# Letting the first of two diagonal LSTM chains run ahead while the second half of the images loads

### What does this kernel compute?

```python
i_s = einsum('oi,bihw->bohw', w_is, skew(gn(x))) + b_is
def step(carry, ist):                      # 127 steps, one for each diagonal
    h, c = carry
    h_shift = pad(h, one row)[:, :, :-1]
    gates = ist + w_ss[:, :, 0] @ h_shift + w_ss[:, :, 1] @ h + b_ss
    o, f, ig = sigmoid(gates[:, :3*C]);  g = tanh(gates[:, 3*C:])
    c_new = f * c + ig * g
    h_new = o * tanh(c_new)
out = x + unskew(hs)
```

### Which lines change?

`LEAD` goes from 1 to 11: chain 0 makes its steps 0 to 10 while the images of chain 1 are read, and the pieces of their statistics are spread over those eleven units on VectorE, ScalarE and TensorE. From step 52 of chain 0 on, chain 1 makes two steps for each one of chain 0, until the distance is 1 again. ScalarE takes images 4, 9, 11, 12 and 14 (four of the second half). It now makes one pass over an image, the sum of squares about a shift estimated from 64 columns, while TensorE makes the column sums by float32 matmuls with an identity. The first store and the fourth load of chain 0 are issued ahead of the load of image 14. A sigmoid is issued early, and the waits of the input products for free PSUM are now one for each gate.

```diff
-LEAD = 1
+LEAD = 11
+CATCH_UP = 52
+SAMPLE = 64
-SCALAR_STATS = (4, 9, 12)
+SCALAR_STATS = (4, 9, 11, 12, 14)
+EARLY = {14: 0}
...
 def plan_units():
-    units = [(0, t) for t in range(LEAD)]
-    for t in range(STEPS - LEAD):
-        units += [(1, t), (0, t + LEAD)]
-    return units + [(1, t) for t in range(STEPS - LEAD, STEPS)]
+    units, t = [(0, t) for t in range(LEAD)], 0
+    for ahead in range(LEAD, STEPS):
+        for _ in range(2 if ahead >= CATCH_UP and ahead - t > 1 else 1):
+            units.append((1, t))
+            t += 1
+        units.append((0, ahead))
+    return units + [(1, t) for t in range(t, STEPS)]
+def twice(u):
+    return u > LEAD and UNITS[u][0] == UNITS[u - 1][0] and u + 1 < len(UNITS) and UNITS[u + 1][0] != UNITS[u][0]
...
 # sync
-            for m in range(B, NB):
-                load_image(m)
+            for m in range(B, NB + 1):
+                if m in EARLY:
+                    store(0, EARLY[m])
+                    load(0, EARLY[m] + XBUF)
+                if m < NB:
+                    load_image(m)
...
 # vector, in the loop over the units
                 cell_update(u, c, t)
+                if u > 0 and UNITS[u - 1][0] == c:
+                    add_x(c, t - 1)
                 if share:
                     normalise_first(c, k + 1, *share)
+                elif u < LEAD:
+                    late_chunks(1)
...
-                if u + 1 == LEAD:
-                    for n in range(early, early + late):
-                        chunk_stats(n)
+                if u < LEAD:
+                    late_chunks(late * (u + 1) // LEAD - taken[0])
...
 # scalar
+            def squares_piece(number, part):
...
+                if part == 0:
+                    act.wait_ge(s_sums, sums_ready(nc.scalar.activation(
+                        junk(part, SAMPLE), image_ap(m, 0, SAMPLE), ACT.Identity, scale=-1.0 / SAMPLE,
+                        accum_out=shift_of)))
+                junk_used.append(sums_ready(nc.scalar.activation(
+                    junk(part, size), image_ap(m, part * size, size), ACT.Square, bias=shift_of,
+                    accum_out=squares[:, number, part:part + 1])))
...
+            nc.scalar.activation(early_sigmoid[:], down[:, 0:1], ACT.Sigmoid)
...
-                if u + 1 == LEAD:
-                    for n in range(early, early + late):
+                if u < LEAD:
+                    for n in range(early + late * u // LEAD, early + late * (u + 1) // LEAD):
                         stats_piece(n)
...
 # tensor
+            def column_sums(n):
...
+                last = nc.tensor.matmul(banks[1][number % 3][:, 0:SUB], ident32[:], image_ap(m, part * SUB, SUB),
+                                        start=part == 0, stop=part + 1 == CHUNKS)
...
-                input_products(c, t)
+                if u == 0 or not twice(u - 1):
+                    input_products(c, t)
+                if twice(u):
+                    input_products(*UNITS[u + 1])
                 if t > 0:
                     state_products(u, c, t)
+                if u < LEAD:
+                    for n in range(early + late * u // LEAD, early + late * (u + 1) // LEAD):
+                        column_sums(n)
```

More of the change, by code:

```diff
@@ L173, in diagonal_lstm_program @@
         half = sb("half", [P, B], F32)
-        sums = sb("sums", [P, 2, HALVES], F32)
-        minus_mean = sb("minus_mean", [P, 1], F32)
+        early_sigmoid = sb("early_sigmoid", [P, 1], F32)
+        ident32 = sb("ident32", [P, P], F32)
+        minus_shift = sb("minus_shift", [P, len(SCALAR_STATS)], F32)
+        squares = sb("squares", [P, len(SCALAR_STATS), HALVES], F32)
+        power2 = sb("power2", [P, len(SCALAR_STATS), 2], F32)
         moments = sb("moments", [P, NB, 2], F32)
@@ L203, in diagonal_lstm_program @@
         s_moments = sem("moments_of_image_ready")
+        s_ident = sem("identity_ready")
+        s_columns = sem("column_sums_ready")
         s_sums = sem("scalar_sums_ready")
@@ L222, in diagonal_lstm_program @@
         s_fig = sem("gates_f_i_g")
+        s_read_f = sem("gate_sum_f_read")
+        s_read_i = sem("gate_sum_i_read")
         s_read = sem("gate_sums_read")
@@ L302, in _ @@
                 k, i = place(t)
-                if i + 1 == BLOCKS[k][1]:
+                if i + 1 == BLOCKS[k][1] and not (c == 0 and k in EARLY.values()):
                     store(c, k)
@@ L314, in _ @@
             centred = [0] * CH
+            added = [0] * CH
             def link(ins):
@@ L492, in add_x @@
                 nc.vector.tensor_tensor(out, out, h, ALU.add).then_inc(s_out[c], 1)
+                added[c] += 1
             def start(c):
@@ L506, in _, with late_chunks @@
             late = CHUNKS * len(VECTOR_STATS) - early
+            def late_chunks(count):
+                for n in range(early + taken[0], early + taken[0] + count):
+                    chunk_stats(n)
+                taken[0] += count
+            taken = [0]
             for n in range(CHUNKS):
@@ L520, in _ @@
                 cell_update(u, c, t)
+                if u > 0 and UNITS[u - 1][0] == c:
+                    add_x(c, t - 1)
                 if share:
                     normalise_first(c, k + 1, *share)
+                elif u < LEAD:
+                    late_chunks(1)
+                if u > 0 and UNITS[u - 1][0] == c:
+                    dve.wait_ge(s_out[c], added[c])
                 h_high(u, c, t)
@@ L527, in _ @@
                         split_low(before, kb + 1, *share_at(kb, ib))
-                if u > 0:
+                if u > 0 and UNITS[u - 1][0] != c:
                     add_x(*UNITS[u - 1])
@@ L580, in gates_large @@
                                                 scale=down[:, 0:1])
+                    if g == F:
+                        last.then_inc(s_read_f, 1)
+                    if g == I:
+                        last.then_inc(s_read_i, 1)
                     if g == GT:
@@ L588, in tanh_cell, with sums_ready @@
                 nc.scalar.activation(cell_g[:, c, 1, a:a + n], cell_g[:, c, 0, a:a + n], ACT.Tanh).then_inc(s_tc, 1)
-            def link(ins):
-                summed.append(summed[-1] + 1)
+            def sums_ready(ins):
+                summed[0] += 1
                 ins.then_inc(s_sums, 1)
-                act.wait_ge(s_sums, summed[-1])
-            def stats_piece(n):
[L598 to L607, removed]
-                else:
[L609 to L623, removed]
@@ L625, in _, with junk @@
-            summed = [0] * HALVES
+                return summed[0]
+            def junk(part, size):
+                if len(junk_used) >= HALVES:
+                    act.wait_ge(s_sums, junk_used[-HALVES])
+                return x_lo[:, 1, part, 0:size]
+            def squares_piece(number, part):
+                m = SCALAR_STATS[number]
+                j, size = m % STAGES, H * W // HALVES
+                for piece in range(part * PIECES // HALVES, (part + 1) * PIECES // HALVES):
+                    act.wait_ge(s_stage[j][piece], 16 * (m // STAGES + 1))
+                shift_of = minus_shift[:, number:number + 1]
+                if part == 0:
[5 more added lines that the diff above has]
+                    accum_out=squares[:, number, part:part + 1])))
@@ new lines, in moments_piece @@
+            def moments_piece(number):
+                m = SCALAR_STATS[number]
+                mean_of, second = moments[:, m, 0:1], power2[:, number, 0:1]
+                act.wait_ge(s_columns, number + 1)
+                mean_at = sums_ready(nc.scalar.activation(
+                    junk(0, SUB), banks[1][number % 3][:, 0:SUB], ACT.Identity, scale=1.0 / (H * W), accum_out=mean_of))
+                act.wait_ge(s_sums, junk_used[-1])
+                junk_used.append(mean_at)
+                nc.scalar.activation(squares[:, number, :], squares[:, number, :], ACT.Identity, scale=1.0 / (H * W),
+                                     accum_out=second).then_inc(s_stage_read[m % STAGES], CHUNKS)
+                act.wait_ge(s_sums, mean_at)
+                square_at = sums_ready(nc.scalar.activation(
+                    power2[:, number, 1:2], mean_of, ACT.Square, bias=minus_shift[:, number:number + 1]))
+                act.wait_ge(s_sums, square_at)
+                nc.scalar.activation(moments[:, m, 1:2], power2[:, number, 1:2], ACT.Identity, scale=-1.0,
+                                     bias=second).then_inc(s_act_moments, 1)
@@ L626, in _ @@
+            def stats_piece(n):
+                number, part = divmod(n, HALVES + 1)
+                if part < HALVES:
+                    squares_piece(number, part)
+                else:
+                    moments_piece(number)
+            summed = [0]
+            junk_used = []
             normed = [0] * CH
             act.wait_ge(s_scales, 1)
+            nc.scalar.activation(early_sigmoid[:], down[:, 0:1], ACT.Sigmoid)
             nc.scalar.activation(w_split[:, 0], w_nat[:], ACT.Identity, scale=up[:, 0:1])
```

(42 more changed lines are left out.)

### What does the profiler show before the change?

One profiled execution on the slowest core, in us unless ns is written; L12 is line 12 of the kernel. 1 busy time (PEld: TensorE's weight loads), 2 busy tenths in 40 slices (PEclk: granted clock), 3 DMA queues, 4 the chain that ended last, 5 costly groups with the idle time before them and its releaser, 6 DMA issues.

```text
span 1155.4 us, 23270 instructions
## 1 busy us (share of the span) xinstructions
PE 1048.5 (91%) x9468; PEld 737.2 (64%) x9468; DVE 956.8 (83%) x2354; ACT 727.3 (63%) x1395; POOL 13.7 (1%) x13
## 2 busy tenths in 40 slices
PE   1006899999999999999999999999999999999997
PEld 1005899998776655555444444555566677899996
DVE  8697889988988887979696878687877877888887
ACT  2363568887766665656564656565666777788654
POOL 3000000000000000000000000000000000000000
PEclk9999999999999999999999999999999999999998
DMA  9991213221123031221302021203021122112110
GB/s 366 412 413 52 76 56 87 95 85 51 72 106 114 1 123 59 75 102 36 118 19 105 32 77 56 96 28 115 1 105 63 35 87 79 69 50 63 43 57 31
DMA packets 28475, 107.18 MB, mean 93 GB/s; under 512 B 4048, under 2 KB 6736, under 8 KB 27344
## 3 DMA queue, kind: packets, MB, share of 16 engines
q1 hardware_dynamic: 28368, 105.69, 25.2%
HBM read 70.06 MB, written 35.62 MB: 91 GB/s over the span
## 4 chain that ended last, share of the span: by engine, by line
PE 77%; DVE 13%; issue 5%; ACT 3%; DMA 2%; SPq 0%; POOLq 0%; POOL 0%; DVEq 0%
PE gate L745 34%; PE gate L731 25%; PE gate L749 8%; PE gate L751 8%; DVE h_hi L463 2%; ACT cell_g L588 2%; DVE stats L331 2%; DVE fio L450 1%; DVE cell_g L452 1%; DVE h_lo L474 1%; DMA stage<-in_x 1%; DVE h_out L468 1%; DVE x_lo L424 1%; DVE x_raw L492 1%; ACT x_norm L558 1%
## 5 line engine op out<-in xcount | busy, mean ns | idle before, releaser
L745 PE MATMUL gate<-h_hi,w_t 128*128 128x17 f16 (+62 forms) x4032 | 548.7, 275 | 9.5 <-DVE h_hi L463 4.4
L579 ACT ACTIVATE fio<-gate,bias,down 128x192 f32<-128x192 f32 (+53 forms) x510 | 305.6, 633 | 240.9 <-PE gate L751 238.6
L745 PEld LDWEIGHTS gate<-h_hi,w_t 128*128 128x128 f16 x4032 | 322.0, 98 | 150.0 <-DVE h_hi L463 10.0
L731 PE MATMUL gate<-x_hi,w_t 128*128 128x8 f16 (+31 forms) x2032 | 357.5, 273 | 0.0
L731 PE MATMUL gate<-x_lo,w_t 128*128 128x8 f16 (+31 forms) x1016 | 267.3, 273 | 0.0
L450 DVE TENSOR_TENSOR fio<-fio,cell_g 128x18 f32<-128x18 f32 (+63 forms) x254 | 176.5, 695 | 91.6 <-ACT cell_g L579 85.4
L749 PE MATMUL gate<-h_lo,w_t 128*128 128x17 f16 (+62 forms) x1008 | 243.3, 275 | 2.3 <-DVE h_lo L476 1.3
L751 PE MATMUL gate<-h_lo,w_t 128*128 128x17 f16 (+62 forms) x1008 | 243.1, 275 | 0.0
L731 PEld LDWEIGHTS gate<-x_hi,w_t 128*128 128x128 f16 x2032 | 177.3, 98 | 66.9
L463 DVE TENSOR_TENSOR h_hi<-fio,cell_g 128x9 f16<-128x9 f32 (+63 forms) x254 | 108.9, 429 | 78.1 <-ACT cell_g L588 74.3
L545 ACT CAST x_hi<-x_norm 128x192 f16<-128x192 f32 (+23 forms) x174 | 125.2, 719 | 61.5 <-DVE x_norm L408 45.5
(11 more groups left out here) (68 smaller groups left out, 391.4 us busy)
## 6 DMA issues: line engine op xcount, KB each, us to landing
stage<-in_x SPq DMA_DIRECT2D x48, 512.0 KB, 12.2
x_raw<-in_x SPq DMA_DIRECT2D x16, 512.0 KB, 14.8
x_raw<-in_x_diag SPq DMA_DIRECT2D x4, 1024.0 KB, 4.9
out_diag<-x_raw SPq DMA_DIRECT2D x4, 1024.0 KB, 3.8
x_raw<-in_x_diag SPq DMA_DIRECT2D x4, 960.0 KB, 4.6
out_diag<-x_raw SPq DMA_DIRECT2D x4, 960.0 KB, 3.7
x_raw<-in_x_diag SPq DMA_DIRECT2D x4, 896.0 KB, 4.5
out_diag<-x_raw SPq DMA_DIRECT2D x4, 896.0 KB, 3.5
```

The costliest lines, as they stand in the source:

```text
L579: last = nc.scalar.activation(out, banks[c][g][:, 0:n], func, bias=bias[:, g:g + 1], scale=down[:, 0:1])
L731: last = nc.tensor.matmul(out[g][:, 0:m], w_t[:, l, g, IS, :], moving, start=not small(t) and number == 0, stop=t == 0 and number == 2, sk ...
L745: nc.tensor.matmul(out[g], w_t[:, l, g, part, :], h_hi[:, c, a + shift:a + shift + n], start=False, stop=False, skip_group_check=True)
```

### How fast was the old version?

| what | before |
|---|---|
| median of 3 runs | 1157.11 us |
| profiled execution | 1157.2 us |
| span of its trace | 1155.4 us |
| TensorE (PE) busy | 1048.5 us (91%) |
| VectorE (DVE) busy | 956.8 us (83%) |
| ScalarE (ACT) busy | 727.3 us (63%) |
| mean granted TensorE clock | 0.997 of full |
| chain that ended last, by engine | PE 77%, DVE 13%, issue 5%, ACT 3%, DMA 2% |

### What did the forecast say?

TensorE was taken to bound the kernel after the loading stretch, whose length was put at VectorE's work. 1157.1 - 16.7 + 5 + 2 = 1147.4, stated as 1148 us, between 1141 and 1157, with 0.80 for faster.

### What happened to the run time?

About level: a run takes 0.19% less time than it did.

The kernel takes 1154.48 us, the median of 13 runs (1153.33 to 1157.12), beside 1156.88 us of the kernel before (13 runs, 1156.33 to 1157.44). The ratio is 0.9981 with a 95% interval of 0.9972 to 0.9990: 2.4 us faster.

The account below looks back on a forecast made before the run.

Parts of the forecast that it names:

- The units taken out behind the start: Ten units of chain 0 leave the stretch bound by TensorE, at 1.67 us a unit: 16.7 us saved.
- uneven pairs and double steps: Large units paired with small ones between the chains, and double steps covering less latency: together 2 us lost.
- The middle and the tail unchanged: In the middle TensorE stays full with the same work; the tail is unchanged because the distance is 1 again.
- The delay of the second chain's start: Loading stretch: VectorE loses about 10 us of image passes and gains 15 us of units, so chain 1 starts 5 us later.
- ScalarE's passes "fit": Loading stretch: ScalarE's four passes of twice 2.00 us and its ten units fit, adding no time.
- fit between the steps: Loading stretch: TensorE's float32 column sums, with no measured row, were taken to fit at roughly the length of VectorE's work.
- The loads: From 58 to about 91 us the DMA engines were taken as full; no separate time was given.
- The rival named in the prediction: Loading stretch: sums, pieces and chunks in line with latency, 5 us a unit, start 20 us later, 1162 us; slower: 0.12.

### Why was the prediction wrong?

It said 1148 us, 9 us faster; the kernel came out 2.4 us faster (1154.48 beside 1156.88).

**The units taken out behind the start: right in size.** Ten units of the first chain moved from the stretch bound by TensorE into the loading stretch. I put them at 16.7 us, less 2 us for uneven pairs and double steps, 14.7 together. Between the second chain's first step and step 62 of the first chain the traces show 515.27 us before and 501.17 after, 14.1 us. The two terms are not separated by any run, so only their sum is borne out. TensorE's busy time between its first matmul of the second chain and step 62 fell from 508.6 to 496.2 us, and its idle time from 8.0 to 6.3. The catching up costs 2.6 us of TensorE's idle time from 400 to 611 us, where before it had none, waiting for the low part of h.

**The middle and the tail unchanged: right.** From step 62 on the two traces run 3.1 us apart to the end.

**The delay of the second chain's start: the step that failed.** I made it 5 us, from VectorE's work alone: 10 us of image passes out, 15 us of units in. That work was sized well: VectorE had 6.1 us more to do in the stretch (37.99 us after, 31.86 before). But the start came 11.1 us later (102.36 and 91.28 us). The missing part is idle time: VectorE, which before idled 1.0 of 32.9 us, idled 6.7 of 44.7. What failed is the assumption that the stretch stays as long as VectorE's work, because ScalarE's passes "fit" and TensorE's float32 column sums "fit between the steps". The sums had no measured price then; they took 0.94 us each, and with them TensorE was busy all 34 us from 58 to 92. An engine stays full only as long as everything in its order is ready when its turn comes, and before the change it was: images one after the other, read as they landed. Now statistics chunks, units, image pieces and loads take turns, and each unit goes round TensorE, ScalarE and VectorE.

**The main cause of the measured outcome** is therefore this: the lead takes 14.1 us out behind the second chain's start and gives 11.1 us of it back by starting that chain later, because in the loading stretch units, image passes and loads now wait for one another, and it is longer than any one engine's work. The runs show that no single resource holds it. With seven eighths of TensorE's column sums left out, the start came 0.4 us earlier, which is not clear of noise; with seven eighths of VectorE's and ScalarE's late passes left out, 2.0 us; with seven eighths of the last two images not loaded, 1.6 us; with all three left out, 5.7 us (96.66 and not 102.36), and 5.4 us of delay were still there. Each of these is one execution. Where the column sums were left out, the units at first came earlier (the eighth by 2.4 us, by 4.1 with all three left out), and VectorE then waited 1.28 and 2.75 us for the load of block 3 of the first chain, which stands behind images 12 and 13 and an early store. The granted clock fell with the sums as well, to a mean of 0.59 to 0.65 from 58 to 92 us beside 0.95, so that these runs do not price the sums alone.

A lead of 6 shows the loads as a limit of their own. With five units ahead and not ten, the start was at 100.51 us, 8.0 us later than with a lead of 1 and the same statistics (92.47), and the kernel took 1158.33 us. VectorE waited 7.14 us of that stretch for image 15, whose loads went out from 85.34 us, behind the early store and load; with a lead of 1, which has no early store, they went out from 74.15. No run has a lead of 6 without the early store, so how much of the 8.0 us belongs to the units and how much to the store stays open. The five units brought nothing at that price. The next five delay the start by only 1.85 us more and bring 5.9 us behind it, which is the whole gain over a lead of 1 (614.74 to 610.67 us at step 62).

**The loads.** The prediction took the DMA engines as full and left them at that. They were full before (share 0.96 or more to 88 us) and are not after: 0.77 over the loading stretch. A buffer is released when its image has been read, and those passes now take turns with the units. Image 14 is issued at 83.15 us, 13.8 us later than before (69.35), and 8.3 us of SyncE's time ahead of it went into waiting for the early store. Taking the early store and the load behind it off SyncE's queue brought image 15 2.5 us ahead and the start 0.3 us (1153.32 us, ratio to before 0.9966, 0.9954 to 0.9979, an interval that overlaps the change's own): late as the loads are, they are not what holds the end alone.

**The clock.** The prediction had no term for TensorE's clock. In the change the granted clock was 0.50 (1.2 GHz) from 104 to 112 us, after TensorE had run out of column sums and waited for the statistics, and the first unit behind the start has 97 columns. Its 40 matmuls took 3.2 us, from 108.60 to 111.80 (0.08 us each); at 2.4 GHz the next one of 105 columns runs at 0.046 us each, 1.8 us for 40. That is about 1.4 us lost, already within the 14.1. With a lead of 1 the idle time is followed by units of 8 and 17 columns, and the granted clock reads 0.50 from 98 to 106 us. That kernel's trace runs 1.0 us behind the one before at step 0 of the second chain and at step 62 alike. This does not show that the slow clock is free there, because the kernel before was probably slow at that point too (last section). The Trainium skill, in "TensorE: Matmul & The Clock Gate", Part 1, says that the throttled state is the default and that activity releases it; the 0.50 after the idle stretch agrees with it.

The rival named in the prediction (statistics in line with the chain's latency, 5 us a unit, a start 20 us later, 1162 us) came nearer in mechanism and was about twice too large: the units came at about 4.1 us each (from 57.71 us for the first to 98.68 for the eleventh), and the start 11.1 us later.

What stays open: the 5.4 us of delay that are left with all three cut are not taken apart further. The load of block 3 and the three units behind it stand in that trace, but no run took them away, and the column sums were not left out together with the early store moved to ScalarE's queue. The waits for PSUM by gate and the early sigmoid were not run by themselves either. And the times of the change scatter more (1153.33 to 1157.12 us in 13 runs) than those of before (1156.33 to 1157.44); no run here shows why.

### What carries over to other kernels?

To fill an engine's idle stretch with another chain's steps, count the stretch by rounds and not by work: how many turns go round all engines, how long one takes with everything that stands in each engine's order, and when a buffer is released by it. Look at the loads as well: here the buffers came free later and an early store stood ahead of the last images, image 14 went out 13.8 us later, and a lead of 6 lost 8.0 us at the start, 7.14 us of VectorE waiting for the last image among them. The first units moved brought nothing and the next five brought the gain, so a lead tried at one length says little about another. A full engine in the profile is no proof that it sets the length: TensorE was busy 41.4 of 44.7 us, and leaving out 26 us of it gave back 0.4. And leaving work out changes more than the work: there the granted clock fell from 0.95 to 0.61 of full.

### What did the runs show of the hardware?

The granted clock of the kernel before reads 1.00 through 34.9 us in which TensorE did nothing, and so it seems never to have slowed. The duration of the same float32 matmul pair says otherwise. It takes 0.57 to 0.60 us where the trace has the clock at 0.50 (102.36 and 103.72 us in the change) and 0.36 to 0.39 us where it is still at full, as with the early store on ScalarE's queue (0.36 at 102.06 us) and with a lead of 1 (0.39 at 92.47). In the kernel before it took 0.59 and 0.60 us at 91.28 and 92.67 us: that is the slow pair, under a row that shows 1.00. The rows of the clock seem to miss a fall there; the duration of a matmul that occurs in both traces is the surer witness. Other executions of the kernel before point the same way: 1157.02 us with a mean granted clock of 0.996 and 1157.03 us with 0.962, the same time under two readings.

A float32 column sum over 512 columns took 0.94 us at the full clock and 1.88 us at half (two of them in 3.76 us at 56.79 us), where a float16 matmul of 440 columns starts every 0.19 us. So the forty sums are 38 us of TensorE for five images.
